# Last two norms of a batch on GpSimd, half of the next tile 1 added early, and rows 8 and 9 re-laid in DRAM and turned by VectorE

## What was changed

- Rows 8 and 9 join rows 6 and 7 in `relaid`, and VectorE turns them behind the sum and variance of L3's group 0, once L3's product of group 2 is done; the flips of these rows on TensorE and their copies on ScalarE go, in seven of the eight batches.
- The norms of L3's groups 2 and 3 move from VectorE to GpSimd.
- VectorE adds columns 1024 to 1535 of tile 1 (row 14) at once after the variance of group 3; of its add of tile 1 after the last flip, columns 1536 to 2047 remain.

```diff
-    RELAID = [SPLIT + 1, SPLIT + 2]
+    RELAID = [*range(SPLIT + 1, SPLIT + 5)]
     TURNED = [*range(SLOTS), *RELAID, EXTRA, SPLIT]
     FIRST = len(TURNED)
-    FLIP_AFTER = {(2, 14): (8, 10), (3, 2): (10, 11), (3, 6): (11, 12)}
+    FLIP_AFTER = {(3, 2): (10, 11), (3, 6): (11, 12)}
 # ScalarE, keep_row per group g
-                        for n in ((), (), range(FIRST, SLOTS * 2), range(SLOTS * 2, FIRST_BARE))[g]:
+                        for n in ((), (), (), range(FIRST, FIRST_BARE))[g]:
 # VectorE
+            def begin_second_tile(b):
+                dve.wait_ge(row_loaded[K_slot(T - 2)], K_loaded(b, T - 2))
+                add_columns(1, POOL_COLS, (T - SLOTS) * P)
...
                 add_columns(0, (T - SLOTS) * P, N).then_inc(dve_added, 1)
                 restart()
-                add_row(1)
+                add_columns(1, (T - SLOTS) * P, N).then_inc(dve_added, 1)
...
                     dve.wait_ge(acc_done, b * ACC_ALL + (ACC_L3 + 2))
-                    for I in RELAID:
+                    for I in RELAID[0:2]:
                         turn_row(b + 1, I)
                 for g in range(NG):
                     sum_L3(b, g, result, seen, grp)
                     variance_L3(g)
                     if not is_last:
+                        if g == 0:
+                            dve.wait_ge(acc_done, b * ACC_ALL + (ACC_L3 + 3))
+                            for I in RELAID[2:4]:
+                                turn_row(b + 1, I)
                         if g < 2:
                             turn_row(b + 1, (EXTRA, SPLIT)[g])
...
                     if g < 2 or is_last:
                         normalise_L3(b, g)
                 if not is_last:
-                    normalise_L3(b, 2)
-                    normalise_L3(b, 3)
+                    begin_second_tile(b + 1)
...
             begin_first_tile(0)
+            begin_second_tile(0)
 # GpSimd
+                def normalise_L3(g):
+                    pool.wait_ge(rstd_ready, b * X_ALL + (X_L3 + g + 1))
+                    for t in range(g * G, (g + 1) * G):
+                        last = pool.tensor_scalar(xb[:, t, :], yv[g % 2][:, t - g * G, :], moments[:, t, 0:1],
+                                                  rstd[:, t:t + 1], ALU.subtract, ALU.mult)
+                    last.then_inc(x_ready, 1)
+                    pool.wait_ge(x_ready, b * X_ALL + (X_L3 + g + 1))
...
                     power(rstd[:, g * G:(g + 1) * G], var[:, g * G:(g + 1) * G], G, rstd_ready)
                     if g == 2 and not is_last:
                         begin_second_tile(b + 1)
+                    if g >= 2 and not is_last:
+                        normalise_L3(g)
```

## The program it belongs to

```python
# adj: (8, 2048, 2048) fp32, x: (8, 2048, 64) fp32
Ws = 0.5 * (adj + swapaxes(adj, -1, -2));  K = Ws * sigmoid(U @ U.T)
d = rsqrt(max(K.sum(-1), eps));  L0 = w_scale * einsum('bnm,bmc->bnc', K * d[:, :, None] * d[:, None, :], x)
x = layernorm(x + L0)
h = x;  for W, b in 3 layers: h = relu(einsum('bij,bjd->bid', adj, h @ W + b))
x = layernorm(x + (h @ Wout + bout) * nodemask)
x = layernorm(x + einsum('bij,bjc->bic', adj, x) / adj.sum(1) @ W_neighbors + x @ W_self + bias)
a = adj + eye;  r = a.sum(-1) ** -0.5
x = layernorm(x + relu(einsum('bnm,bmu->bnu', r * a * r, x @ W_l3)))
```

## Baseline

| what | before |
|---|---|
| median of 3 runs (lowest to highest) | 2283.08 us (2279.1 to 2283.59) |
| profiled execution, its own time | 2278.64 us |
| profiled span | 2276.9 us |
| busy: TensorE, VectorE, ScalarE, GpSimd | 94%, 82%, 57%, 32% |
| granted TensorE clock, mean | 0.993 |
| chain that ended last: TensorE, VectorE | 64%, 25% |
| GpSimd: power of 128x4 values (L1300) x136 | 1049 ns each |
| GpSimd: power of 128x1 values (L1300) x128 | 1366 ns each |
| copies into `relaid` (L340), 256 KB each, x56 | 5.1 us to landing |

### One profiled run, no edit

One profiled execution on the slowest core, in us unless ns is written; L12 is line 12 of the kernel. 1 busy time (PEld: TensorE's weight loads), 2 busy tenths in 40 slices (PEclk: granted clock), 3 DMA queues, 4 the chain that ended last, 5 costly groups with the idle time before them and its releaser, 6 DMA issues.

```text
span 2276.9 us, 30272 instructions
## 1 busy us (share of the span) xinstructions
PE 2142.4 (94%) x10520; PEld 1203.9 (53%) x10520; DVE 1856.2 (82%) x3883; ACT 1298.9 (57%) x1642; POOL 736.0 (32%) x601
## 2 busy tenths in 40 slices
PE   6899998999889998899998999989998899989998
PEld 5258542585426844268442784427744287433863
DVE  2999689996899958999599995998859888698974
ACT  6677246772477715767167660667517675176740
POOL 1800348003470034700356003740138301282022
PEclk9999999999999999999999999999999999999999
DMA  7720565205752067420683207722177122670000
GB/s 273 239 38 2 93 215 183 38 1 93 236 161 38 1 102 251 138 38 1 109 273 110 38 6 142 271 73 38 26 167 261 38 38 46 167 259 1 1 1 10
DMA packets 567531, 239.88 MB, mean 105 GB/s; under 512 B 539990, under 2 KB 540884, under 8 KB 553428
## 3 DMA queue, kind: packets, MB, share of 16 engines
q1 hardware_dynamic: 567380, 237.95, 40.4%
HBM read 233.57 MB, written 18.87 MB: 111 GB/s over the span
## 4 chain that ended last, share of the span: by engine, by line
PE 64%; DVE 25%; issue 3%; ACT 3%; DMA 2%; POOL 1%; SPq 1%; POOLq 0%; DVEq 0%
PE ps L540 22%; DVE work L1015 11%; PE ps L552 10%; PE ps L554 10%; PE ps L553 10%; DVE work L991 6%; PE ps L566 3%; DVE adjT L1006 3%; PE ps L656 3%; DMA rows<-in_adj 2%; PE ps L502 2%; PE ps L644 1%; PE ps L576 1%; DVE xa L984 1%; POOL rstd L1300 1%
## 5 line engine op out<-in xcount | busy, mean ns | idle before, releaser
L1147 DVE TENSOR_TENSOR adj_lo<-adjT,adj_hi 128x1024 fp32r<-128x1024 f32 x512 | 614.1, 1223 | 68.4 <-PE ps L554 36.0
L860 ACT ACTIVATE adj_hi<-adjT 128x1024 fp32r<-128x1024 f32 x512 | 541.1, 1060 | 171.4 <-PE ps L554 171.4
L1300 POOL TENSOR_TENSOR rstd<-var,neghalf 128x4 f32<-128x4 f32 (+1 forms) x136 | 142.7, 1049 | 1373.8 <-DVE var L978 1124.5
L552 PE MATMUL ps<-adj_hi,msg_hi 128*128 128x512 f32 x1024 | 408.8, 399 | 1.0
L554 PE MATMUL ps<-adj_hi,msg_lo 128*128 128x512 f32 x1024 | 399.2, 390 | 0.0
L553 PE MATMUL ps<-adj_lo,msg_hi 128*128 128x512 f32 x1024 | 398.8, 390 | 0.0
L789 ACT ACTIVATE ps<-ps 128x1024 f32<-128x1024 f32 x256 | 259.1, 1015 | 120.3 <-PE ps L516 120.1
L834 ACT ACTIVATE work<-ps 128x512 f32<-128x512 f32 x96 | 57.2, 596 | 469.2 <-PE ps L540 406.4
L1316 POOL TENSOR_TENSOR work<-rows,adjT 128x1024 f32<-128x1024 f32 x128 | 302.6, 2364 | 57.6 <-DMA rows<-in_adj 42.3
L1015 DVE SCALAR_TENSOR_TENSOR work<-ps,work 128x1024 f32<-128x1024 f32 x256 | 305.9, 1222 | 17.4 <-ACT ps L789 10.2
L576 PE MATMUL ps<-work,xs 128*64 128x512 f32 x1024 | 260.3, 610 | 9.0 <-ACT xs L809 9.0
(11 more groups left out here) (105 smaller groups left out, 2296.3 us busy)
## 6 DMA issues: line engine op xcount, KB each, us to landing
rows<-in_adj SPq DMA_DIRECT2D x108, 1024.0 KB, 4.9
rows<-in_adj SPq DMA_DIRECT2D x80, 512.0 KB, 5.5
rows<-in_adj SPq DMA_DIRECT2D x112, 256.0 KB, 4.6
relaid<-in_adj SPq DMA_DIRECT2D x56, 256.0 KB, 5.1
rows<-relaid SPq DMA_DIRECT2D x14, 768.0 KB, 4.3
work<-in_adj SPq DMA_DIRECT2D x28, 256.0 KB, 4.5
xa<-in_x SPq DMA_DIRECT2D x32, 128.0 KB, 2.6
half_sums<-work SPq DMA_DIRECT2D x256, 0.5 KB, 2.1
```

What stands on the lines that cost most here:

```text
L552: pe.matmul(ps[:, g, :], msg_hi[:, k, :], adj_hi[:, h, o, :], start=(k == 0), stop=False)
L860: act.activation(adj_hi[:, n % HI_SLOTS, :, :], piece(n), ACT.Copy).then_inc(hi_ready, 1)
L1147: dve.tensor_sub(adj_lo[:, n % LO_SLOTS, :, :], piece(n), adj_hi[:, n % HI_SLOTS, :, :].bitcast(fp32)).then_inc(lo_ready, 1)
L1300: pool.tensor_tensor(dst, base, neghalf[:, 0:cols], ALU.pow).then_inc(done, 1)
```

## Measured

About level: a run takes 0.41% more time than it did.

| what | before | after |
|---|---|---|
| median of 12 runs each (lowest to highest) | 2283.84 us (2279.1 to 2287.54) | 2292.28 us (2287.59 to 2303.15) |
| ratio to the kernel before, 95% interval | | 1.0041 [1.003, 1.0051] |
| profiled execution, its own time, and span | 2278.64, 2276.9 us | 2294.32, 2292.3 us |
| granted TensorE clock, mean | 0.993 | 0.986 |
| chain that ended last: TensorE, VectorE, GpSimd | 64%, 25%, 1% | 62%, 26%, 4% |

What follows compares the result with a forecast made beforehand. TensorE's queue, up to the flips' last copy that lets VectorE go on with L0, was taken to set the end of seven batch boundaries; 1.6 us saved at each, 11 us in sum, gave 2272 us, range 2262 to 2283.

Steps and rivals of the forecast that it cites:

- The gain that was forecast: At seven batch boundaries, TensorE's flips, the copies and L0 behind them move up: 1.6 us each, 11 us in sum.
- Without the flips of rows 8 and 9 TensorE waits for row 10, and of 4 us about 1.5 remain: TensorE's queue at each boundary: group 3 starts about 4 us sooner, but row 10 is loaded only at 589.5 to 590.
- Two added turns nearly fit into VectorE's idle time: VectorE ahead of group 1's sum: two turns of 1024 columns, 1.1 us each, where it sat idle for 2.06 us.
- Norms that leave VectorE clear its queue when the last copy lands: VectorE before L0, with half of tile 1's add going ahead: perhaps 0.2 us more, as L0's weighing awaits a sigmoid.
- It would be slower if GpSimd came a microsecond late to the first degree's power while the row's load eats TensorE's gain: 2290 us: GpSimd's two norms precede that power; row 10's load takes the whole gain: 7 us more. Slower by over 0.2%: chance 0.13.
- The doubled copies to scratch fall where the DMA queues idle: DMA queues at the boundaries: the doubled copies to scratch come in idle time; no cost was put in the sum.

## Afterwards

### Why the prediction was wrong

The forecast was 2272 us, 0.5% faster; measured were 2292.28 against 2283.84 us, 0.41% slower.

**The main cause of the longer time is the place of the two norms: GpSimd's queue is too long for a boundary that ends earlier.** Between tile 1's add and the first degree's power GpSimd now has the norm of group 2, a power and the norm of group 3. From the end of the add to the start of the power that takes 6.6 us where nothing disturbs it (889.40 to 895.98 us at the third boundary) and 7.3 to 8.2 us at the three boundaries where the copies land early (606.85 to 615.01 at the second). VectorE has the degree 3.5 to 4.3 us after the same add there, and the power comes 3.0 to 4.6 us behind it, where the kernel before had 0.1 us. ScalarE then waits 3.1 to 3.8 us with its late copies behind, TensorE 4.3 to 4.9 us, and its clock falls to the 1.2 GHz level behind the wait; layer L0 takes 68.2 to 68.6 us instead of 62.9 to 63.2. Three boundaries of seven in the profiled execution lost 16.4 us in this way. With the norms put back on VectorE and the rest of the change kept, every L0 took 62.4 to 62.7 us and the kernel 2284.31 us (1.0011 of before, against 1.0041). With the boundaries made early at all seven, by eight extra matmuls that keep TensorE busy, L0 was long at all seven and the kernel took 2306.36 us (1.011); the same with the norms on VectorE took 2286.33 us (1.0011).

**The gain that was forecast did not come because TensorE's clock fell.** The stretch from L0's sums to the last flip, which should have become 11 us shorter over seven boundaries, went from 1510.1 to 1510.7 us, with 37.6 us of it at the 1.2 GHz level instead of 13.7.

Point by point:

- *Without the flips of rows 8 and 9 TensorE waits for row 10, and of 4 us about 1.5 remain.* Right in size where the clock stays up behind that wait: at the second boundary the flip of row 10 and the last copy came 2.2 us sooner, and with an equal 3.4 us at the low level the whole stretch is 1.8 us shorter on average. Wrong as a gain at each of seven boundaries: at six, the clock fell to the 1.2 GHz level behind the wait of 2.32 to 2.66 us for this row, and eight matmuls behind it took 3.68 us instead of 1.94 in one of them. With 6.8 us at the low level, at four boundaries, the stretch took 216.4 to 216.7 us, with 3.4 us 214.8. This is the step that lost the gain: the sum took the clock as given, and a wait that stays as free.
- *Two added turns nearly fit into VectorE's idle time.* Right: they took 2.37 us, and group 1's sum started 0.2 us later (595.24 less 1.66, against 593.35).
- *Norms that leave VectorE clear its queue when the last copy lands.* Right for VectorE, and the step that made the kernel slower: they were priced as work that leaves, and at nothing in the sum where they go. The four instructions of group 2's norm, 0.98 us in sum on VectorE, take 2.3 to 2.8 us on GpSimd, and 3.65 to 3.84 us where they meet VectorE's last adds.
- *It would be slower if GpSimd came a microsecond late to the first degree's power while the row's load eats TensorE's gain: 2290 us.* GpSimd did come late, but not in this way: 3.0 to 4.6 us late at three boundaries instead of one at seven, and it was the clock, not the load, that ate TensorE's gain. That 2290 is so near 2292.28 is luck.
- *The doubled copies to scratch fall where the DMA queues idle.* They land as fast as before (5.2 us against 5.1). Their cost was not tried by itself; kernels with them and with the norms on VectorE are at 1.0011.

The norms alone on GpSimd, in the kernel before, cost nothing that can be measured (2282.48 us, 1.0009 [0.9998, 1.002]): there the last copy lands 1.8 to 2.5 us behind GpSimd's add, and the power is only 0.8 us behind its degree. So the loss in L0 is one of two parts together. Nor do the re-laying and the early half of tile 1's add pay without it: with the norms on VectorE the copies land at 607.2 us at the second boundary, but VectorE is busy with the norms until 609.6, and at four other boundaries the clock falls behind the wait for row 10. To let VectorE's adds wait for the norm took L0 back to 62.5 to 62.9 us (once 65.1) and still left 2289.71 us; with TensorE kept busy as well, 2287.95.

What stays open: the clock. TensorE was at the 1.2 GHz level for some 30 us of the launch in the kernel before and in the one with the norms alone moved, and for 55 to 74 us in all with rows 8 and 9 re-laid. The runs show where it fell, not what a version without these falls would take.

### What to carry to other kernels

An operation that is moved to another engine is to be priced there, in that engine's queue: what stands behind it, when it is wanted, and how much earlier that will be if the rest of the change works. A gain upstream shifts every rendezvous behind it; look at the one where the other engine had less than that to spare. And work taken from TensorE ahead of a wait is not all gain where the wait stays: read the granted clock behind the gap before the freed time is counted.

### What the runs showed of the hardware

GpSimd's norm of group 2 (four instructions of 128x64) took 2.3 to 2.8 us where VectorE had at most one whole add of 0.68 us beside it, and 3.65 to 3.84 us at all seven boundaries of the run in which all came early; single instructions went from 0.58 to 2.16 us. The other way round, an instruction of VectorE on 128x4 values that takes 0.17 us took 1.35 us (1726.78 to 1728.13) where GpSimd's add ran until 1728.11. The Trainium skill, page "SBUF — State Buffer", section "SBUF: two separate sides", says that the two engines share a port pair under an exclusive lock held for a whole instruction, and that VectorE wants it for an instruction in a 2-port performance mode, or for one with two SBUF inputs beside a GpSimd instruction that reads SBUF. The longer norms, which read SBUF, beside adds with two SBUF inputs agree with it. The instruction on 128x4 values has one input; whether it ran in such a mode no trace here shows.

TensorE's clock fell behind waits of 2.32 to 2.66 us for row 10 at six boundaries of the changed kernel and stayed up behind the one of 2.04 us. It stayed up behind one of 2.39 us in the kernel before, between the flips of rows 8 and 9, and fell behind one of 1.87 us where the adds wait for the norm: the length of the wait alone did not decide it here.
